# Leaky scores of a first graph attention from ScalarE's Relu and TensorE's sums in PSUM

## The edit

ScalarE makes relu(score) times 0.8 for each tile (`bend`), TensorE adds 0.2 times the row scores and the mask, transposed by the product itself, in psA or psD (`straight`), and VectorE's one remaining instruction per tile adds both, negates and takes the minimum. The transposes and copies of the mask are gone. The selection of tile 6 stands in the first attention, beside that of tile 5, instead of ahead of the second attention.

```diff
@@ ScalarE
+            def bend(g, t):
+                if t >= 2:
+                    act.wait_ge(score_ready, 16 * g + t - 1)
+                nc.scalar.activation((tmp, hcT)[t % 2][:, :], psC[:, :], ACT.Relu, bias=colneg[:, t:t + 1]).then_inc(bend_sb, 1)
...
+                bend(g, 0)
+                bend(g, 1)
                 for t in range(T):
                     softmax(g, 0, t)
+                    if t + 2 < T:
+                        bend(g, t + 2)
                     if t >= 1:
                         scale_rows(g, t - 1)
@@ VectorE, masked, layer 0
+                    dve.wait_ge(bend_sb, 8 * g + t + 1)
+                    dve.wait_ge(line_ps, 8 * g + t + 1)
+                    V.tensor_tensor_reduce(out=score[:, t % 2, :], in0=(tmp, hcT)[t % 2][:, :], in1=(psA, psD)[t % 2][:, :],
+                                           scale=-1.0, scalar=3e38, op0=ALU.add, op1=ALU.min,
+                                           accum_out=negmax[:, t:t + 1]).then_inc(score_ready, 1)
@@ VectorE, the first attention
+            def attention1(g, q, ahead):
+                if ahead:
+                    select_pass(g + 2, q, 5, 0)
+                    select_pass(g + 2, q, 6, 0)
+                for t in range(T):
+                    masked(g, 0, t)
+                    if ahead:
+                        select_pass(g + 2, q, 5, t + 1)
+                        select_pass(g + 2, q, 6, t + 1)
+                    if t >= 1:
+                        invert_sum(g, t - 1)
...
                 norm(q, left)
-                if left >= 2:
-                    select(g + 2, q, (6,))
@@ TensorE
-            def transpose_mask(g):
...
+            def straight(g, t):
+                line = (psA, psD)[t % 2]
+                if t == 0:
+                    pe.wait_ge(mask_ready, 3 * g + 1)
+                    pe.wait_ge(proj_sb, 2 * g + 1)
+                elif t == 1:
+                    pe.wait_ge(scores_sb, 2 * g + 1)
+                else:
+                    pe.wait_ge(score_ready, 16 * g + t - 1)
+                for h in range(2):
+                    nc.tensor.matmul(line[:, COLS[h]], score_w[:, 4, :], hT[:, COLS[h]], start=True, stop=False, skip_group_check=True)
+                for i in range(T):
+                    last = nc.tensor.matmul(line[:, i * P:(i + 1) * P], mask[:, i, t * P:(t + 1) * P], ident_bf[:, :],
+                                            start=False, stop=True, skip_group_check=True)
+                last.then_inc(line_ps, 1)
...
                 project(g, 0)
+                straight(g, 0)
+                straight(g, 1)
                 for t in range(T):
                     pe.wait_ge(prob_sb, 16 * g + t + 1)
                     pe.wait_ge(gz_ready, 8 * g + t + 1)
                     for h in range(N // HALF):
                         cols = slice(h * HALF, (h + 1) * HALF)
                         last = nc.tensor.matmul(psB[:, cols], gz[:, t % 2, :], prob[:, t % 2, cols], start=(t == 0), stop=(t == T - 1))
                     last.then_inc(pv_done, 1)
+                    if t + 2 < T:
+                        straight(g, t + 2)
```

More of the change, by code:

```diff
@@ L75, in gnn_stack @@
         att_cols = sb("att_cols", [P, 4], F32)
-        score_w = sb("score_w", [P, 4, P], F32)
+        score_w = sb("score_w", [P, 5, P], F32)
         conv_w = sb("conv_w", [P, 4, C], F32)
@@ L103, in gnn_stack @@
         mask = sb("mask", [P, T, N], BF16)
-        maskT = sb("maskT", [P, T, N], BF16)
         hn = sb("hn", [P, T, C], F32)
@@ L139, in gnn_stack @@
         counts = psC[:, 0:T * KINDS].rearrange("p (t c) -> p t c", t=T)
-        psDb = psD[:, :].bitcast(BF16).rearrange("p (h t i) -> p h t i", h=2, t=T)
         consts_ready = sem("consts_ready")
@@ L152, in gnn_stack @@
         dve_turn = sem("dve_turn")
+        act_turn = sem("act_turn")
         pe_turn = sem("pe_turn")
@@ L182, in gnn_stack @@
         mask_ready = sem("mask_ready")
-        maskT_ps = sem("maskT_ps")
-        maskT_sb = sem("maskT_sb")
+        bend_sb = sem("bend_sb")
+        line_ps = sem("line_ps")
         hn_ready = sem("hn_ready")
@@ L480, in projections @@
                 act.wait_ge(rows_ps, 2 * g + 1 + layer)
-                nc.scalar.mul(rowneg02[:, :], psC[:, :], SLOPE)
+                if layer == 1:
+                    nc.scalar.mul(rowneg02[:, :], psC[:, :], SLOPE)
                 act.wait_ge(columns_ps, 2 * g + 1 + layer)
-                nc.scalar.mul(colneg[:, :], psD[:, 0:T], SLOPE - 1.0).then_inc(scores_sb, 1)
+                nc.scalar.mul(colneg[:, :], psD[:, 0:T], (1.0 - SLOPE, SLOPE - 1.0)[layer]).then_inc(scores_sb, 1)
                 act.wait_ge(proj_ps, 2 * g + 1 + layer)
@@ L571, in iteration @@
                 nc.scalar.copy(hT[:, :], psB[:, :]).then_inc(hT_sb, 1)
-                if left >= 1:
-                    move_maskT(g)
                 for h in range(2):
@@ L576, in iteration @@
                     nc.scalar.copy(aggT[:, COLS[h]], psC[:, COLS[h]]).then_inc(aggT_sb, 1)
-                if left == 0:
-                    move_maskT(g)
                 if left >= 1:
@@ L581, in iteration @@
                 projections(g, 0)
+                act.wait_ge(scores_sb, 2 * g + 1)
+                act.sem_inc(act_turn, 1)
+                bend(g, 0)
+                bend(g, 1)
                 for t in range(T):
                     softmax(g, 0, t)
+                    if t + 2 < T:
+                        bend(g, t + 2)
                     if t >= 1:
@@ L629, in _ @@
             turned = psB[:, 0:HALF].rearrange("p (l a c) -> p l a c", l=2, a=2)
-            score_w_v = score_w[:, :, :].rearrange("p (l a) c -> p l a c", l=2)
-            nc.scalar.mul(score_w_v[:, :, 0, :], turned[:, :, 0, :], -1.0)
+            score_w_v = score_w[:, 0:4, :].rearrange("p (l a) c -> p l a c", l=2)
+            nc.scalar.mul(score_w[:, 0, :], turned[:, 0, 0, :], 1.0 - SLOPE)
+            nc.scalar.mul(score_w[:, 2, :], turned[:, 1, 0, :], -1.0)
+            nc.scalar.mul(score_w[:, 4, :], turned[:, 0, 0, :], SLOPE)
             nc.scalar.copy(score_w_v[:, :, 1, :], turned[:, :, 1, :]).then_inc(score_w_sb, 1)
@@ L745, in head, with leaky, masked @@
                 moments((1, h0[q])).then_inc(norm0_ready, 1)
[L747 to L756, removed]
+            def leaky(g, t):
                 if t >= 2:
-                    dve.wait_ge(score_ready, 16 * g + 8 * layer + t - 1)
+                    dve.wait_ge(score_ready, 16 * g + 8 + t - 1)
                 return step(V.scalar_tensor_tensor(out=(tmp, hcT)[t % 2][:, :], in0=psC[:, :], scalar=colneg[:, t:t + 1],
                                                    in1=rowneg02[:, :], op0=ALU.add, op1=ALU.min))
-            def masked(g, layer, t, made):
+            def masked(g, layer, t, made=None):
                 n = 8 * layer + t
@@ L767, in masked @@
                     dve.sem_inc(dve_turn, 1)
[L768 to L773, removed]
+                if layer == 0:
+                    dve.wait_ge(bend_sb, 8 * g + t + 1)
+                    dve.sem_inc(dve_turn, 1)
+                    dve.wait_ge(line_ps, 8 * g + t + 1)
+                    dve.sem_inc(dve_turn, 1)
+                    V.tensor_tensor_reduce(out=score[:, t % 2, :], in0=(tmp, hcT)[t % 2][:, :], in1=(psA, psD)[t % 2][:, :],
+                                           scale=-1.0, scalar=3e38, op0=ALU.add, op1=ALU.min,
+                                           accum_out=negmax[:, t:t + 1]).then_inc(score_ready, 1)
+                else:
+                    dve.wait_ge(dve_step, made)
+                    V.tensor_tensor_reduce(out=score[:, t % 2, :], in0=(tmp, hcT)[t % 2][:, :], in1=mask[:, t, :],
+                                           scale=1.0, scalar=3e38, op0=ALU.add, op1=ALU.min,
+                                           accum_out=negmax[:, t:t + 1]).then_inc(score_ready, 1)
@@ L775, in attention @@
+            def attention1(g, q, ahead):
                 if ahead:
-                    select_pass(g + 2, q, t_ahead, 0)
-                made = leaky(g, layer, 0)
+                    select_pass(g + 2, q, 5, 0)
+                    select_pass(g + 2, q, 6, 0)
                 for t in range(T):
[L779 to L791, removed]
+                    masked(g, 0, t)
[4 more added lines that the diff above has]
+                        invert_sum(g, t - 1)
@@ L793, in invert_sum, with attention2 @@
+            def attention2(g, q, ahead):
+                if ahead:
+                    select_pass(g + 2, q, 7, 0)
+                made = leaky(g, 0)
+                for t in range(T):
+                    after = leaky(g, t + 1) if t + 1 < T else None
+                    masked(g, 1, t, made)
+                    made = after
+                    if ahead:
+                        select_pass(g + 2, q, 7, t + 1)
             def invert_sum(g, t):
@@ L844, in iteration @@
                 dve.wait_ge(kinds_sb, 8 * g + 8)
```

(28 more changed lines are left out.)

## What the kernel has to compute

```python
h = x @ W                                   # 1024 x 128
s1 = h @ a1;  s2 = h @ a2
e = leaky_relu(s1[:, None] + s2[None, :], 0.2)
att = where(adj > 0, e, -9e15)
att = softmax(att, axis=0)
x = x + elu(att @ h)
```

## The kernel as it stood

| what | value |
|---|---|
| median of 3 runs | 1871.19 us (1870.13 to 1874.44) |
| the profiled execution, its time | 1869.31 us |
| its span | 1867.3 us |
| VectorE busy | 1493.8 us (80%), 2502 instructions |
| TensorE busy | 969.9 us (52%) |
| ScalarE busy | 677.3 us (36%) |
| GpSimd busy | 1171.8 us (63%) |
| selection pass of VectorE, MAX8 and MATCH_REPLACE8 | 1222 and 1209 ns each |
| leaky score of the first attention (L755) | 64 times, 1288 ns each |
| masked minimum of the first attention (L769) | 64 times, 1215 ns each |
| copies of the transposed mask (L512) | 64 times, 1032 ns each |

### One profiled run, no edit

One profiled execution on the slowest core, in us unless ns is written; L12 is line 12 of the kernel. 1 busy time (PEld: TensorE's weight loads), 2 busy tenths in 40 slices (PEclk: granted clock), 3 DMA queues, 4 the chain that ended last, 5 costly groups with the idle time before them and its releaser, 6 DMA issues.

```text
span 1867.3 us, 17791 instructions
## 1 busy us (share of the span) xinstructions
PE 969.9 (52%) x5350; PEld 638.7 (34%) x5350; DVE 1493.8 (80%) x2502; ACT 677.3 (36%) x1118; POOL 1171.8 (63%) x1120
## 2 busy tenths in 40 slices
PE   0000006237654775447644676377554774578477
PEld 0000004026231633235322634164323642454263
DVE  8999834988898987998899988998889836853663
ACT  2000003225343443335433444354433554444343
POOL 0067777777777857776677767785777767760000
PEclk9999997768877877868778787777766888788989
DMA  5223324221552235222532145223521152221000
GB/s 177 82 88 84 85 73 123 61 72 45 154 149 53 63 112 174 63 70 66 161 112 61 49 149 143 58 63 111 172 63 48 46 164 51 51 79 46 0 1 12
DMA packets 105886, 160.38 MB, mean 86 GB/s; under 512 B 29670, under 2 KB 72684, under 8 KB 105708
## 3 DMA queue, kind: packets, MB, share of 16 engines
q1 hardware_dynamic: 70380, 89.47, 14.9%
q0 software_dynamic: 35328, 69.08, 14.9%
HBM read 145.04 MB, written 13.44 MB: 85 GB/s over the span
## 4 chain that ended last, share of the span: by engine, by line
DVE 33%; PE 20%; POOL 20%; issue 19%; ACT 6%; DMA 2%; POOLq 0%; DVEq 0%; ACTq 0%; SPq 0%
POOL gath L389 18%; DVE top L712 8%; DVE key L714 6%; PE psB L1107 5%; PE psA L1024 4%; DVE score L769 3%; DVE best L740 3%; PE psA L1073 2%; DVE stats L675 2%; DVE key L701 2%; ACT maskT L512 1%; PE psB L993 1%; PE psA L1088 1%; PE psC L1137 1%; ACT prob L496 1%
## 5 line engine op out<-in xcount | busy, mean ns | idle before, releaser
L389 POOL DMA_INDIRECT gath<-h_rows,order x976 | 1034.3, 1060 | 353.3 <-issue 348.1
L712 DVE MAX8 top<-key 128x8 f16<-128x1024 f16 x256 | 309.1, 1222 | 7.5 <-DVE key L701 0.9
L740 DVE TENSOR_REDUCE best<-gath 128x128 f32<-128x3200 f32 (+3 forms) x64 | 221.7, 3477 | 80.7 <-DMA gath<-h_rows,order 79.7
L496 ACT ACTIVATE prob<-score,negmax 128x1024 f32<-128x1024 f32 x128 | 147.0, 1149 | 294.1 <-DVE negmax L769 168.1
L1107 PE MATMUL psB<-prob,gz 128*128 128x512 f32 x256 | 144.2, 697 | 187.3 <-ACT gz L506 187.3
L714 DVE MATCH_REPLACE8 key<-top,key 128x1024 f16<-128x1024 f16 x192 | 231.6, 1209 | 0.0
L993 PE MATMUL psB<-ident,hn 128*128 128x128 f32 x192 | 52.1, 428 | 233.6 <-ACT hn L535 216.4
L1024 PE MATMUL psA<-mask,score 128*128 128x512 bf16 x768 | 169.3, 380 | 1.0 <-ACT score L567 0.8
L398 POOL DMA_INDIRECT lists<-idx,position x64 | 66.2, 1035 | 127.7 <-DVE position L731 110.0
L1107 PEld LDWEIGHTS psB<-prob,gz 128*128 128x128 f32 x256 | 50.1, 215 | 276.2 <-ACT prob L496 223.9
L535 ACT ACTIVATE hn<-xs,shift,root 128x128 f32<-128x128 f32 x168 | 66.9, 480 | 204.3 <-DVE shift L688 204.3
(11 more groups left out here) (135 smaller groups left out, 1837.1 us busy)
## 6 DMA issues: line engine op xcount, KB each, us to landing
raw<-in_adj_dram SPq DMA_DIRECT2D x64, 512.0 KB, 3.8
kraw<-in_adj_dram SPq DMA_DIRECT2D x64, 512.0 KB, 5.8
gath<-h_rows,order POOLq DMA_INDIRECT x976, 2.6
h<-in_x_dram SPq DMA_DIRECT2D x8, 512.0 KB, 10.5
h_rows<-h SPq DMA_DIRECT2D x8, 512.0 KB, 7.6
xs<-in_x_dram SPq DMA_DIRECT2D x8, 512.0 KB, 4.2
hn<-agg_rows SPq DMA_DIRECT2D x8, 512.0 KB, 6.5
out_dram<-xs SPq DMA_DIRECT2D x8, 512.0 KB
```

Of the source, the lines that this page charges most:

```text
L389: return nc.gpsimd.indirect_dma_start(out=dst, out_offset=None, in_=h0_rows[q][:, :], in_offset=bass.IndirectOffsetOnAxis(ap=order[q][:, t ...
L496: nc.scalar.activation(prob[:, t % 2, :], score[:, t % 2, :], ACT.Exp, bias=negmax[:, t:t + 1], scale=-1.0, accum_out=total[:, t:t + 1]).t ...
L712: last_pass[t] = step(V.max(top[:, t, eight], keys))
L740: V.tensor_reduce(out=best[:, t, :], in_=rows.rearrange("p (s c) -> p c s", c=C), axis=AX_X, op=ALU.max).then_inc(reduced, 1)
```

## On the chip

The kernel now needs 12.8% more time.

The changed kernel takes 2110.53 us (2109.48 to 2111.02, 4 runs) against 1870.66 us (1869.45 to 1874.44, 4 runs): 1.1279 times the time, 95% interval 1.1261 to 1.1297, or 240 us more. The forecast was 2012 us with a range up to 2065: the direction and the cause hold, the size doesn't.

What follows compares the result with a forecast made beforehand. VectorE was taken as the limit where the change acts, now waiting in a loop through TensorE: +23 us in each of six graphs (+138), +10 for the last two, less a few us of small waits. Forecast 2012 us, range 1960 to 2065.

Steps and rivals of the forecast that it cites:

- A loop of one turn per tile, about 8.9 us: First attention, from the third tile on: each masked minimum waits through a loop of 8.9 us, against 3.7 us without waiting.
- the term for TensorE: In one turn of the first attention: 3.7 us for four 512-column products and 0.6 us for eight mask products.
- The rest of the turn: Same turn: minimum with its read 1.3 us, two passes 2.4, reciprocal 0.1, scaling 0.39, hand-overs about 0.4.
- Two selection passes in the turn cost 2.4 us: First attention: VectorE issues the reciprocal only after the next tile's masked minimum and two selection passes, 2.4 us a turn.
- The transposed mask gives back 4 us a graph: Without the transposed mask, the wait for the linear layer behind it goes: 19.1 us in some five graphs, 4 each.
- The bared projection costs 5 us in six graphs: Before the second attention: tile 6's moved passes no longer cover the second projection, baring 5 us per graph with selection.
- The last two graphs cost 10 us together: Graphs without selection passes: loop as long, but longer transposes and gather waits absorb some, +10 us together.
- The first six graphs cost 138 us: Graphs with selection: +32 -10 -4 +5 = +23 us each, +138 us over six.
- A few us of small waits vanish elsewhere: Outside the per-graph terms: small waits vanish, a gain of a few us.
- With the lines ahead of need, 1,800 us: Strongest way to the other side: lines done ahead of need save about 11 us a graph, 1,800 us; faster 0.04.

## Afterwards

### Why the prediction was right in its cause and too small in its size

The main cause: the change put TensorE's new line for tile t+2 behind the weighted sum of tile t. That sum needs ScalarE's scaling, and the scaling needs the reciprocal that VectorE issues only after the masked minimum of tile t+1 and two selection passes; the masked minimum of t+2 needs the line. So reciprocal, scaling, sum, line and masked minimum follow one another in every tile from the third on, and VectorE, the limiting engine, waits 371.7 us before 53 of its 64 masked minima, 348.7 of it in the 48 turns from the third tile of each graph on. With the line put ahead of the sum and nothing else changed the kernel took 1849.2 us instead of 2110.5, and the waits for the line fell to 92.8 us. Because that order is 1.3% faster than the kernel before, neither the amount of work nor taking the leaky scores from VectorE was the trouble; the place of one call in TensorE's order was. The Trainium skill, page "TensorE: Matmul & The Clock Gate", section "The mechanism", says that matmuls start and finish in program order. The trace agrees: no row product of a line starts in the 4.24 us in which TensorE idles before a sum, though its own inputs are there.

Point by point:

- **A loop of one turn per tile, about 8.9 us.** Right as a mechanism, mis-sized. The 48 turns took 10.3 us on average. The step that failed is the term for TensorE, 3.7 us for four 512-column products and 0.6 for the mask products. It was read in the kernel before where such products followed each other at full clock (granted clock 1.00 from 792.1 to 795.8 us). In the loop TensorE idles 4.1 to 4.5 us in most turns, its clock falls to the lower level of 1.2 GHz, and from 816 to 874 us sum and line together take 5.9 to 7.0 us instead of 4.3. The rest of the turn was priced at 4.6 us and took 4.2 in the turn from 838.39 us. The weighted sums, the same products, are busy 195.2 us in the changed kernel and 129.2 with the line ahead; the row products of the lines 153.5 and 129.9. For the 48 turns the mis-sizing makes 68 us of the 98 us that the forecast is short, 52 in the six graphs with selection and 16 in the last two.
- **Two selection passes in the turn cost 2.4 us.** They are in the chain, but taking one away gains little: with tile 6's passes put back in their old place the turns shortened by 0.4 us on average, and the kernel took 2109.6 us. ScalarE's exponential and its relu for a later tile stand beside the passes and last nearly as long.
- **The transposed mask gives back 4 us a graph.** Too high: the wait for the linear layer fell from 29.9 to 14.8 us over the first six graphs, 2.5 us each.
- **The bared projection costs 5 us in six graphs.** Right as a wait: 37.8 us in 6 waits, 6.3 each. As a cost to the kernel it is not shown at that size. With only this move made to the kernel before there were 31.5 us in 6 such waits, but the kernel took 1882.9 us against 1874.0, 9 us more.
- **The last two graphs cost 10 us together.** Wrong, and the other large miss. They took 348.1 us from the first mask to the end, and now 419.8, 71.7 us more. The prediction had said that their loop is as long, which by its own sum is some 31 us a graph, 62 in all, and then set some 52 us of gains against it. In fact their first attentions grew by 81 us from first to last masked minimum (46.1 to 126.9), and only 9 us came back elsewhere. Of the miss of 62 us, 16 is the longer turn and 46 is gains that aren't there. The wait for the linear layer fell there only from 27.9 to 24.2 us. Gather waits of 17.5 us went, but part of that was lost again: before the first two tiles of each of these graphs VectorE waits 22.5 us for lines in all, where it had waited 14.5 us before its first leaky instruction.
- **The first six graphs cost 138 us.** They took 1237.3 us from first mask to first mask, and 1406.4 now: 169 us, 31 more than forecast. The longer turn is 52 of that. The smaller gain from the mask and the longer projection waits add 17. Against it stand small waits that went: those for reciprocals (20.4 us before), and 9.9 us of those for gathers.
- **A few us of small waits vanish elsewhere.** The forecast took some 7 us off for this. Some 30 us of small waits did go, but inside the first six graphs, where they are already in the 169 us; before the first graph the span changed by less than 1 us. So these 7 us are the rest of the miss.
- **With the lines ahead of need, 1,800 us.** The right order, priced too high: that kernel took 1849.2 us, 25 us less than the kernel before instead of some 70. Its turns are 4.7 us in the later tiles, not 3.6, and it still waits 92.8 us for lines.

### What to carry to other kernels

When work for a later tile is given to an in-order engine, ask what the instruction ahead of it waits for. If that is something the limiting engine issues late, the new work closes a loop, and the engine that was relieved waits longer than it was relieved. Put the work that depends on little ahead of the work that waits for much. And when a new wait is priced, TensorE's products are not priced from rows where it ran without pause: the wait itself can cost it its clock.

### What the runs showed of the hardware

TensorE's clock fell where it idled longer, but the idle time before a sum does not settle it alone. In the kernel before, from 772 to 784 us, it idles 1.77 us before each sum; the granted clock is 1.00 (2.4 GHz) and the sum takes 1.96 us. In the changed kernel it idles 4.1 to 4.5 us in most turns. Here is one sum of each, the kernel before first:

```profile
773.53 1.96 PE L1107 MATMUL psB<-prob,gz 128*128 128x512 f32 x4 [1.77 <-ACT gz L506]
...
827.51 3.78 PE L1119 MATMUL psB<-prob,gz 128*128 128x512 f32 x4 [4.24 <-ACT gz L506]
```

Windows of the changed kernel over two sums and the line between them (stretch, its us, busy us and instructions of PE, PEld, DVE, ACT and POOL, granted clock, DMA share, GB/s):

```profile
827.50:831.30 3.80, 3.79 (x5) 1.73 (x6) 0.00 (x0) 0.00 (x0) 2.89 (x4) 0.50 0.24 45
831.30:834.10 2.80, 2.72 (x12) 1.18 (x11) 0.00 (x0) 0.00 (x0) 2.19 (x3) 0.82 0.35 66
838.40:841.50 3.10, 3.10 (x5) 1.38 (x6) 0.00 (x0) 0.00 (x0) 2.49 (x3) 0.62 0.25 69
```

The first sum runs at 0.50 throughout. Values between 0.5 and 1 are means of stretches in which the clock rose from the lower level to the upper. The line behind the sum has most of its time at the upper level, and where the line's row products are left out, four sums looked at ran at 0.50 throughout and the kernel lost part of what it had saved. The Trainium skill, page "TensorE: Matmul & The Clock Gate", section "What's actually happening", says that the array is held at 1.2 GHz when idle and let go to 2.4 GHz by activity. The trace agrees, with 0.50 in a sum behind 4.24 us of idle time and 0.82 in the line behind it. Why the sum takes 3.78 us in some turns and 2.93 in others behind the same idle time of 4.24 us is not settled by these runs. Nor is why, with tile 6's passes back in their old place, a sum took 3.78 us behind 3.11 us of idle time in one graph (granted clock 0.50) and 1.96 behind 3.26 us in another (1.00). These turns were 10.1 and 7.4 us, so the clock is worth 2.7 us a turn there.
